# Attention row sums: one float32 product per tile, or three bfloat16 parts in two halves

**Trace summary.** How to read it: one execution, slowest core, us unless ns; L and a number is a source line. 1 busy time by engine, 2 the same in 40 slices (tenths; PEclk the granted TensorE clock), 3 DMA queues, 4 the chain that set the end, 5 groups by cost and what they waited for, 6 DMA issues and landing times. The chain is left out here.

```text
span 1193.8 us, 15854 instructions
## 1 busy us (share of the span) xinstructions
PE 1116.9 (94%) x5551; PEld 890.3 (75%) x5551; DVE 938.6 (79%) x1250; ACT 646.9 (54%) x833; POOL 832.1 (70%) x839
## 2 busy tenths in 40 slices
PE   4989999999999998889999999999999988779996
PEld 4878888888888887788888888888887777344443
DVE  7778888885888997758888888688887777877773
ACT  3476566664666666545666666556676655311110
POOL 3697888785878885587888888667976555135552
PEclk9999999999999998999999999999999999889998
DMA  5020000001000000000200000100000207758871
GB/s 194 19 90 26 27 18 19 18 27 37 18 18 27 19 19 18 18 27 19 96 28 18 26 19 27 27 19 18 27 19 18 80 9 296 316 205 307 305 275 38
DMA packets 31150, 84.63 MB, mean 71 GB/s; under 512 B 6871, under 2 KB 7383, under 8 KB 26848
## 3 DMA queue, kind: packets, MB, share of 16 engines
q1 hardware_dynamic: 22416, 66.23, 16.5%
q0 software_dynamic: 7168, 12.60, 3.1%
q10 hardware_dynamic: 1488, 4.78, 1.0%
HBM read 79.40 MB, written 16.78 MB: 81 GB/s over the span
## 5 line engine op out<-in xcount | busy, mean ns | idle before, releaser
L1355 POOL TENSOR_TENSOR psums<-psums,probs 128x512 f32<-128x512 f32 (+3 forms) x256 | 265.7, 1038 | 74.7 <-ACT probs L761 60.3
L758 ACT ACTIVATE probs<-probs 128x1024 f32<-128x1024 f32 (+1 forms) x160 | 155.9, 975 | 177.8 <-DVE probs L990 177.3
L996 DVE TENSOR_TENSOR p_lo<-probs,p_hi 128x1024 fp32r<-128x1024 f32 (+1 forms) x160 | 194.9, 1218 | 19.7 <-ACT p_hi L771 19.0
L1037 DVE SCALAR_TENSOR_TENSOR acc<-work,rinv,acc 128x512 f32<-128x512 f32 x248 | 179.6, 744 | 31.7 <-PE work L489 31.1
L771 ACT ACTIVATE p_hi<-probs 128x1024 fp32r<-128x1024 f32 (+1 forms) x160 | 155.0, 969 | 68.3 <-POOL probs L1345 48.0
L761 ACT ACTIVATE probs<-probs 128x1024 f32<-128x1024 f32 (+1 forms) x160 | 156.2, 976 | 5.2
L487 PE MATMUL ctx_ps<-p_hi,v_hi 128*128 128x512 f32 (+3 forms) x384 | 131.4, 342 | 7.6 <-DVE p_lo L996 7.3
L487 PE MATMUL work<-xt_hi,w_hi 128*128 128x512 f32 x320 | 129.7, 405 | 6.3 <-DVE xt_lo L1018 4.2
L487 PE MATMUL score_ps<-q_hi,k_hi 128*128 128x512 f32 (+3 forms) x384 | 133.4, 348 | 0.3 <-POOL k_lo L1333 0.3
L488 PE MATMUL score_ps<-q_lo,k_hi 128*128 128x512 f32 (+3 forms) x384 | 133.3, 347 | 0.0
L489 PE MATMUL score_ps<-q_hi,k_lo 128*128 128x512 f32 (+3 forms) x384 | 133.2, 347 | 0.0
(11 more groups left out here) (148 smaller groups left out, 2383.6 us busy)
## 6 DMA issues: line engine op xcount, KB each, us to landing
mask<-masks_dram SPq DMA_DIRECT2D x32, 1024.0 KB, 8.5
w_in<-w_dram SPq DMA_DIRECT2D x45, 256.0 KB, 2.7
wo_in<-wo_dram SPq DMA_DIRECT2D x32, 256.0 KB, 2.7
rows_scratch<-acc SPq DMA_DIRECT2D x2, 2048.0 KB, 8.4
rows_scratch<-late_rows ACTq DMA_DIRECT2D x2, 2048.0 KB, 15.7
acc<-x_dram SPq DMA_DIRECT2D x1, 2048.0 KB, 8.4
acc<-x_dram SPq DMA_DIRECT2D x6, 256.0 KB, 6.0
weight_t<-weight_dram SPq DMA_DIRECT2D x1, 1024.0 KB, 5.2
```

What stands on the lines that cost most here:

```text
L758: f(probs[:, s, 0:w_], probs[:, s, 0:w_], ACT.Tanh, scale=1.0 / (TANH_CAP * DH ** 0.5)).then_inc(tanhed, 1)
L996: v.tensor_tensor(p_lo[:, s, 0:w_], probs[:, c % P_SLOTS, 0:w_], p_hi[:, s, 0:w_].bitcast(F32), ALU.subtract).then_inc(p_split_lo, 1)
L1037: v.scalar_tensor_tensor(out=to, in0=work[:, i % 2, :], scalar=rinv[:, t:t + 1], in1=tile, op0=ALU.mult, op1=ALU.add).then_inc(bank_read, 1)
L1355: p.tensor_tensor(sums, sums, a, ALU.add).then_inc(p_added, 1)
```

**Starting point.**

| what | value |
|---|---|
| time, median of 3 runs | 1194.59 us (1193.52 to 1196.69) |
| the profiled execution: time, span | 1195.59 us, 1193.8 us |
| mean granted TensorE clock of the span | 0.981 of full speed |
| busy in the span: TensorE, VectorE, ScalarE, GpSimd | 1116.9, 938.6, 646.9, 832.1 us |
| busy from 79 to 1014 us (the heads, from their first sum product to their last): the same | 903.23, 758.22, 579.32, 712.18 us of 935.00 |
| granted TensorE clock from 79 to 1014 us | 0.99 |
| TensorE waiting from 100 to 1000 us, largest waits before an operation on `work` | 7.1 us in 16 waits for VectorE's adds to the residual, 4.2 us in 4 for its rope products |

**Task.**

```python
x = x + _L0_attn_ref(_layernorm(x, axis=-1), Wq, Wk, Wv, Wo, bo)
x = x + _L0_ffn_ref(_layernorm(x, axis=-1), weight, scale, expert_masks, router_w)
# in _L0_attn_ref
scores = jnp.einsum('bhtd,bhsd->bhts', q, k)
scores = scores + _alibi(t)[None]
scores = scores / math.sqrt(DQ)
scores = 30.0 * jnp.tanh(scores / 30.0)
scores = jnp.where(causal[None, None], scores, -jnp.inf)
probs = jax.nn.softmax(scores, axis=-1)
ctx = jnp.einsum('bhts,bhsd->bhtd', probs, v)
ctx = ctx.transpose(0, 2, 1, 3).reshape(N, t, H * DV)
return ctx @ Wo + bo
```

**Modification.** The eight float32 products become, for each of the eight blocks, three bfloat16 products that add into the same column. The parts are taken by reading the leading 16 bits of each float32 (`leading`, every second bfloat16 of the tile): the first part is read in place in `psums`, VectorE subtracts it and leaves `psums_1`, whose leading bits are the second part, and GpSimd subtracts that and leaves `psums_2` in bfloat16, the third. The sums of a head are made in two jobs of four blocks. The first half's job stands behind the next head's first unit of scores, the second half's behind that head's third unit, one output product and the first unit's product with v. VectorE's subtractions stand ahead of its fourth unit's bias (first half) and behind the next head's second bias (second half); GpSimd's stand behind its adds of the third unit, and behind the split of the output weight. `psums` has one copy instead of two, and the multiplication by one that started the first 128 columns is now a select.

```diff
     if h == HEADS:
-        return ([("pv", u - LAG) for u in range(LAG)] + [("sum", 0)] + [("out", t) for t in range(NT)])
+        return ([("sum", 0)] + [("pv", u - LAG) for u in range(LAG)] + [("sum", 1)] + [("out", t) for t in range(NT)])
     more = h < HEADS - 1
...
-    total = [("sum", 0)] if h else []
+    total = [[("sum", half)] if h else [] for half in range(2)]
...
-    return (x[0] + s[0] + early[0] + c[0] + x[1] + s[1] + early[1] + c[1] + v + x[2] + s[2] + total + o[0] + late[0]
-            + k[0] + x[3] + c[2] + o[1] + x[4] + s[3] + late[1] + o[2] + x[5] + k[1] + c[3] + o[3] + x[6] + s[4] + o[4]
+    return (x[0] + s[0] + total[0] + early[0] + c[0] + x[1] + s[1] + early[1] + c[1] + v + x[2] + s[2] + o[0] + late[0]
+            + k[0] + x[3] + c[2] + total[1] + o[1] + x[4] + s[3] + late[1] + o[2] + x[5] + k[1] + c[3] + o[3] + x[6] + s[4] + o[4]
             + o[5] + x[7] + c[4] + o[6] + o[7] + x[8])
...
-        psums = sb("psums", [P, 2, T])
+
+
+        psums = sb("psums", [P, T])
+        psums_1 = sb("psums_1", [P, 512])
+        psums_2 = sb("psums_2", [P, 512], BF16)
...
+        def leading(ap):
+
+            return ap.bitcast(BF16).rearrange("p (n a) -> p n a", a=2)[:, :, 1]
...
-            def sum_probs(i, h):
-                pe.wait_ge(p_added, (h + 1) * ADDS)
+            def sum_probs(i, h, half):
+                pe.wait_ge(psums_left_2, 2 * h + half + 1)
                 dst = bank(i)
-                for t in range(NT):
-                    last = mm(dst[:, t:t + 1], psums[:, h % 2, t * P:(t + 1) * P], ones[:, :], start=True, stop=True)
+                for t in range(4):
+                    q = slice(t * P, (t + 1) * P)
+                    all_q = slice((4 * half + t) * P, (4 * half + t + 1) * P)
+                    mm(dst[:, t:t + 1], leading(psums[:, all_q]), ones_b[:, :], start=True, stop=False)
+                    mm(dst[:, t:t + 1], leading(psums_1[:, q]), ones_b[:, :], start=False, stop=False)
+                    last = mm(dst[:, t:t + 1], psums_2[:, q], ones_b[:, :], start=False, stop=True)
                 last.then_inc(bank_filled, 1)
...
-            def invert(h):
-                i = JOB[(h, "sum", 0)]
+            def split_sums(h, half):
+                dve.wait_ge(p_added, h * ADDS + (11 if half else 4))
+                if h or half:
+                    dve.wait_ge(bank_filled, (sum_job(h, 0) if half else sum_job(h - 1, 1)) + 1)
+                own = psums[:, half * 512:half * 512 + 512]
+                v.tensor_tensor(psums_1[:, :], own, leading(own), ALU.subtract).then_inc(psums_left_1, 1)
+
+            def invert(h, half):
+                i = sum_job(h, half)
                 dve.wait_ge(bank_filled, i + 1)
-                v.reciprocal(rinv[:, :], work[:, i % 2, 0:NT]).then_inc(bank_read, 1)
+                if h:
+                    dve.wait_ge(bank_read, EMPTIED[JOB[(h, "out", 4 * half + 3)]])
+                v.reciprocal(rinv[:, 4 * half:4 * half + 4], work[:, i % 2, 0:4]).then_inc(bank_read, 1)
 
             def add_out(h, t):
                 i = JOB[(h, "out", t)]
                 dve.wait_ge(bank_filled, i + 1)
-                if t == 0:
-                    dve.wait_ge(bank_read, EMPTIED[JOB[(h, "sum", 0)]])
+                if t % 4 == 0:
+                    dve.wait_ge(bank_read, EMPTIED[sum_job(h - 1, t // 4)])
...
                     if kind == "qk":
+                        if n == 3:
+                            split_sums(h, 0)
                         bias(c)
+                        if n == 1 and h:
+                            split_sums(h - 1, 1)
                         unsplit = c - 1 if c else None
...
             split(HEADS * NU - 1)
+            split_sums(HEADS - 1, 1)
...
-            work_through(HEADS, steps(HEADS)[:LAG + 1])
+            work_through(HEADS, steps(HEADS)[:LAG + 2])
...
-                sums = psums[:, h % 2, q0:q1]
+                sums = psums[:, q0:q1]
...
+                if u in (0, 2) and h:
+                    pool.wait_ge(bank_filled, sum_job(h - 1, u // 2) + 1)
                 if u == 0:
-                    if h > 1:
-                        pool.wait_ge(bank_filled, JOB[(h - 1, "sum", 0)] + 1)
                     add_probs(h, 1, P, 512, pr(0, P, 512), pr(0, 512, 896))
                     pool.wait_ge(p_added, h * ADDS + 1)
-                    p.tensor_tensor(psums[:, h % 2, 0:P], pr(0, 0, P), ones[:, :].to_broadcast([P, P]), ALU.mult
-                                    ).then_inc(p_added, 1)
+                    p.affine_select(out=psums[:, 0:P], in_=pr(0, 0, P), compare_op=ALU.is_ge, fill=0.0, base=0,
+                                    pattern=[[1, P]], channel_multiplier=-1).then_inc(p_added, 1)
                     add_probs(h, 3, 384, 512, pr(0, 896, 1024))
...
+            def split_sums(h, half):
+                pool.wait_ge(psums_left_1, 2 * h + half + 1)
+                p.tensor_tensor(psums_2[:, :], psums_1[:, :], leading(psums_1[:, :]), ALU.subtract
+                                ).then_inc(psums_left_2, 1)
...
                         if n == 1 and h:
                             split_wo(h - 1)
+                            split_sums(h - 1, 1)
...
                         if n in weights and n >= 2:
                             split_w(weights[n])
+                        if n == 2:
+                            split_sums(h, 0)
...
-            pool.wait_ge(bank_filled, JOB[(HEADS, "sum", 0)] + 1)
+            split_sums(HEADS - 1, 1)
+            pool.wait_ge(bank_filled, sum_job(HEADS - 1, 1) + 1)
```

More of the change, by code:

```diff
@@ L161, in w_hooks, with sum_job @@
     return found
+def sum_job(h, half):
+    return JOB[(h + 1, "sum", half)]
 def w_done(k):
@@ L210, in block_kernel @@
         ones = sb("ones", [P, 1])
+        ones_b = sb("ones_b", [P, 1], BF16)
         minus_half = sb("minus_half", [P, 1])
@@ L280, in block_kernel @@
         far = sb("far", [P, 7 * P])
-        p0 = probs_end - 8192
+        p0 = probs_end - 7168
         w_first = at(p0, "w_first", [P, DC * DH])
@@ L347, in block_kernel @@
         p_split_hi, p_split_lo, p_added = sem("p_split_hi"), sem("p_split_lo"), sem("p_added")
+        psums_left_1, psums_left_2 = sem("psums_left_1"), sem("psums_left_2")
         pv_done = sem("pv_done")
@@ L652, in work_through @@
                     elif kind == "sum":
-                        sum_probs(i, h - 1)
+                        sum_probs(i, h - 1, n)
                     elif kind == "out":
@@ L670, in _ @@
             pe.wait_ge(ident_in_place, 16)
-            pe.wait_ge(ones_set, 1)
+            pe.wait_ge(ones_set, 2)
             def first_turn(t):
@@ L923, in _ @@
             v.memset(ones[:, :], 1.0).then_inc(ones_set, 1)
+            v.memset(ones_b[:, :], 1.0).then_inc(ones_set, 1)
             v.memset(minus_half[:, :], -0.5).then_inc(halves_set, 1)
@@ L1119, in work_through @@
                     elif kind == "sum":
-                        invert(h)
+                        invert(h - 1, n)
                     elif kind == "out":
@@ L1141, in work_through @@
                         v.tensor_copy(earlier_bf[:, :], earlier[:, :]).then_inc(ones_set, 1)
-                        dve.wait_ge(ones_set, 3)
+                        dve.wait_ge(ones_set, 4)
                     elif kind == "pick":
```

**Predicted.** The prediction took TensorE to bound the heads. From 1194.6 us it took 29 us saved on the sums and added 7 us of new waits, giving 1172.6 us; it predicted 1173 us, range 1161 to 1189.

**After the run.** New time over old: 1.0298, so slower.

| what | before | after |
|---|---|---|
| time, median | 1195.64 us (1193.52 to 1197.72) | 1231.21 us (1229.56 to 1233.09) |
| ratio, 95% interval | | 1.0298 (1.0271 to 1.0325) |
| span of the profiled execution | 1193.8 us | 1230.5 us |
| mean granted TensorE clock | 0.981 | 0.968 |

The account below looks back on a forecast made before the run.

Parts of the forecast that it names:

- TensorE bounds the heads: From 79 to 1014 us TensorE is busy 903 of 935 us, so the row sums' time is on the path.
- The saving itself: Sum products on TensorE: 1.70 us a head falls to an estimated 0.8, saving 0.9 us, 29 us in 32 heads.
- The eight routing loads that gave the pace: Called the trace's only bfloat16 128x128 loads: eight in 0.20 us, 0.025 us each, so 24 products take 0.60 us.
- The new work on VectorE and GpSimd: Some 50 us added on VectorE and 59 on GpSimd, mostly in idle time; neither becomes the bound.
- 7 us of new waits: Second half's sums wait for adds, VectorE, then GpSimd; charged about a fifth of TensorE's 32 us idle there.
- The rival that was named: Strided loads keep the float32 pace, 1.90 us a head; with 8 us of new waits, 1209 us; slower overall 0.10.

**Why the prediction was wrong: the gain was priced on TensorE alone, and the places of the sums were not priced.**

The prediction was 1173 us, with faster at 0.85; the kernel took 1231.2 us against 1195.6, 3.0% slower. Its parts, one by one:

- **The main cause: the second half's sums in their new place, and the subtractions that force them there.** Without subtractions and with two copies of psums, the new places took 1203.6 us where the same products in the old place took 1179.3 us, 24 us; with the second half's sums alone put back it was 1178.3 us. The prediction asked only what the sums cost TensorE and how late they come, and never what their place does to the output products. Sums, projections and output products share two banks: with the sums between the first and the second output product, the second one must wait until VectorE has added the first. It starts 0.33 us later, and a plain head, one without weights for k to split, takes 1.17 us longer (26.68 us against 25.51). Over all heads TensorE waited 10.9 us ahead of the second output products and 12.4 us ahead of the sixth, against 0.0 and 1.0 us with the sums put back; in the whole change the second ones waited 8.8 us. That the place costs this is shown; why VectorE's adds are late again at the sixth (at the seventh, when a weight split on GpSimd was moved) is not. Nor can the place be undone alone: in the whole change, with the second half's sums put back, the kernel took 1254.6 us, since TensorE then waited 50.6 us for GpSimd's subtraction.
- **"TensorE bounds the heads", so that all that it saves comes out: failed.** The saving itself was sized well: 0.64 us a head for the 24 products where 0.8 was estimated, 1.06 us saved where 0.9 was forecast. (The eight routing loads that gave the pace were not the only bfloat16 loads of 128x128 in the trace, as the prediction had it; the pace came out all the same.) But the products alone, in the old place, made the kernel only 15 us faster (1179.3 us), and not 34. A plain head fell from 26.58 to 25.54 us, a head in which the weights for k are split as well not at all (32.82 to 32.79 us): in such a head of the kernel before, GpSimd had the low part of the output weight ready only 0.17 us before TensorE, done with the sums, asked for it. The share of busy time (903 of 935 us) could not show this, because the sums were work and cover at once.
- **The new work on VectorE and GpSimd was to fall mostly into idle time: failed.** The forecast was 50 and 59 us of work. Busy time rose by 79 us on VectorE and 121 us on GpSimd. GpSimd's subtraction took about what was said (1.23 us in the mean for 1.29), VectorE's more (0.88 for 0.69, a figure from a subtraction that reads one operand from PSUM), and the select saved less (0.71 us in the mean where 0.29 was taken). The rest is in operations that the change does not touch: GpSimd's split of q rose from 1.29 to 1.56 us in the mean, VectorE's low parts of the exponentials took 224.4 us in all where they took 194.9. That the two engines hold each other up is seen in single pairs (below); that it makes the whole of this rise is not shown. With both subtractions left out the kernel took 1209.3 us, so they cost 22 us: about 15 us by VectorE's (1216.5 us without it) and 8 us by GpSimd's (1223.0 us without it).
- **"7 us of new waits": far too small.** TensorE's waits over the heads are 79 us after, against 31 us before. Moving one of them gained nothing: with the output weight split a unit earlier the 27.9 us ahead of the first output products were gone and the kernel still took 1229.2 us, as waits for VectorE's rope products and adds rose from 28 to 49 us; ahead of the second output products TensorE then waited 28.8 us.
- **The one copy of psums** was not priced at all. GpSimd's adds for a head then wait for the sums of the head before, 27.0 us in 11 waits; the second copy was worth 6 us (1209.3 to 1203.6 us).
- **The rival that was named**, strided loads at the float32 pace, did not happen: they run at 0.025 us each. The kernel ended on the slower side by another way.

Together: 1194.5 us before, less 15 for the products, plus 24 for the places, plus 6 for the one copy, plus 22 for the subtractions, gives 1231 us. The chain of kernels that gives these terms is 1194.5, 1179.3, 1203.6, 1209.3 and 1231.2 us; as each term is a step of this chain, their sum must be the time that was measured, and it proves nothing by itself. The terms hold in this order alone: with the second half's sums in the old place, the subtractions and the one copy together cost 76 us (1178.3 to 1254.6 us), and not 28.

**What to carry to other kernels.**

Before pricing work that leaves one engine's queue, look at what the next operation there needs from the others and when that was ready: sums that ended 0.17 us behind another engine's result were cover, and taking time out of them gave a wait. A small job moved between two users of a pair of banks takes one of them from the second user, so price its place as well as its length. A chain of new steps over two busy engines decides how late the result comes, and with it which place is still free.

**What the runs showed of the hardware.**

VectorE's 128x1024 subtraction and GpSimd's 128x512 one, each of two operands in SBUF, hold each other up in the two cases below: the one that starts first runs at its own pace and the other takes 1.8 to 1.9 times as long. In the kernel with the new places, two copies of psums and no subtractions GpSimd was ahead by 0.04 us:

```profile
227.48 1.31 POOL L1334 TENSOR_TENSOR w_lo<-w_in,w_hi 128x512 fp32r<-128x512 f32 x1
...
227.52 2.35 DVE L1018 TENSOR_TENSOR p_lo<-probs,p_hi 128x1024 fp32r<-128x1024 f32 x1
```

In the kernel with only the products changed VectorE was ahead by 0.06 us:

```profile
221.41 2.30 POOL L1320 TENSOR_TENSOR w_lo<-w_in,w_hi 128x512 fp32r<-128x512 f32 x1
...
221.35 1.21 DVE L1006 TENSOR_TENSOR p_lo<-probs,p_hi 128x1024 fp32r<-128x1024 f32 x1
```

The Trainium skill ("SBUF — State Buffer", SBUF: two separate sides) says that the two engines take a shared pair of ports for a whole instruction, whichever starts first, and that the other blocks. The traces agree to within 0.15 us: VectorE ended 1.08 us after GpSimd's end (227.48 + 1.31 us) in the first case, where it takes 1.21 us undisturbed, and GpSimd 1.15 us after VectorE's end (221.35 + 1.21 us) in the second, where it takes 1.30 us.

A load of 128 columns of every second bfloat16 cost TensorE no more than one of packed columns: in the jobs of twelve, where every third load is packed, products start 0.025 us apart throughout. The Trainium skill ("TensorE: Matmul & The Clock Gate", Weight-path perf modes) allows the fast load packed or strided columns, and the trace agrees.

A long wait can cost a second time. After 3.33 us of TensorE's idleness that ended at 595.78 us the granted clock was half (TensorE's two levels are 1.2 and 2.4 GHz), and it rose to full again between 600 and 604 us. At half, products of 512 columns started 0.43 us apart (596.34 and 596.77 us), at full 0.23 us (253.78 and 254.01 us). These are windows of the kernel after; the first column is the window, the second its length, and the granted clock is the third from the right:

```profile
596.00:600.00 4.00, 4.00 (x13) 3.42 (x14) 1.81 (x3) 1.64 (x2) 4.00 (x4) 0.50 0.18 66
600.00:604.00 4.00, 4.00 (x28) 3.40 (x28) 2.31 (x5) 2.10 (x3) 3.64 (x4) 0.81 0.00 0
604.00:608.00 4.00, 4.00 (x22) 3.28 (x22) 4.00 (x6) 3.29 (x4) 4.00 (x4) 1.00 0.29 78
```

From the first head's split of the output weight to the last one's, the clock stood at half for 41 us after the change and for 17 us before it. By an estimate from these two, at most 12 us of the 36 us that the change costs, half of the difference, are paid in this way. It is probably less: two executions of the changed kernel with a granted clock of 0.968 and 0.978 took 1232.3 and 1230.1 us.
